# Maxima for the first attention: from stored stacked queries to a separate tile, written over the turned queries

## What was changed

The stacked queries are no longer stored or loaded. The attention gets a tile mz of two slots, zeroed once; DVE writes the maxima's parts there, PE turns it, and ACT writes three rows per half over the loaded qT, which the second scores read in place of qm. ACT copies each half by itself. In the preparation, ACT no longer waits for the store; the measuring and normalising of rows run two batches ahead, and the copies of turned rows lie between the middle parts.

```diff
@@ heads_prep
-                sp.wait_ge(low_made, (b + 1) * 2 * NB)
-                sp.dma_start(qs_d[bass.ds(b, 1)].rearrange("b p n -> (b p) n"), qs[:, :, :].rearrange("p t n -> p (t n)"))\
-                    .then_inc(qs_out, 16)
...
             tidy(pool, const)
+            root(1)
             for b in range(0, B):
-                if b + 1 < B:
-                    root(b + 1)
                 for m in range(NB):
...
+                if b + 2 < B:
+                    root(b + 2)
                 pool.wait_ge(qmid_made, (b + 1) * NB)
...
                 at_least(act, qt_mm, b * 9)
-                at_least(act, qs_out, b * 16)
...
-                if not last:
-                    copy_turned(b + 1)
                 for m in range(NB):
                     n = tiles(m)
+                    if not last and 1 <= m < 4:
+                        copy_turned(b + 1, (m - 1,))
                     act.wait_ge(rest_made, b * 2 * NB + 2 * m + 2)
...
             def step(b, par, first, last):
-                if not last:
-                    measure(dve, b + 1, 1 - par)
-                    norm(dve, b + 1, 1 - par)
+                if b + 2 < B:
+                    measure(dve, b + 2, par)
...
                     dve.tensor_copy(qT[:, u, 0:TX], ps[:, (2 * u) % 3, :].bitcast(BF16)).then_inc(qt_cp, 1)
+                    if u == 3 and b + 2 < B:
+                        norm(dve, b + 2, par)
...
+            measure(dve, 1, 1)
+            norm(dve, 1, 1)
@@ attend_heads
+    MR = 3
-        qm = nm.sb("qm", [P, 2, N], BF16)
-        qs = nm.sb("qs", [P, U, NT, P], BF16)
+        mz = nm.sb("mz", [P, 2, NT, P], BF16)
...
-                             (qs[:, u, :, :], qs_d[bi].rearrange("b p (t n) -> (b p) t n", t=NT)[:, :, u * P:(u + 1) * P]),
...
-                    pe.wait_ge(t_cp, pair * QT + n + 1)
+                    pe.wait_ge(t_cp, (pair * QT + n + 1) * 2)
...
-                        mm = pe.transpose(bank[:, t * P:(t + 1) * P], qs[:, u, t, :], eye[:, :])
+                        mm = pe.transpose(bank[:, t * P:(t + 1) * P], mz[:, u, t, :], eye[:, :])
...
-                            mm = pe.matmul(ps[:, bank + s, 0:TH], kT[half(s), u, i * P:(i + 1) * P], qm[half(s), u % 2, cols],
+                            mm = pe.matmul(ps[:, bank + s, 0:TH], kT[half(s), u, i * P:(i + 1) * P], qT[half(s), u, cols],
...
-            def turned(k, u, w):
+            def turned(k, u, w, s):
+                rows_ = slice(s * C, s * C + MR)
                 if w == 0:
-                    cp = act.activation(qm[:, u % 2, 0:TX], bank[:, :], ACT.Identity)
+                    act.activation(qT[rows_, u, 0:TX], bank[rows_, :], ACT.Identity).then_inc(t_cp, 1)
                 else:
-                    for s in range(2):
-                        cp = act.activation(qm[half(s), u % 2, TX:N], bank[half(s), s * TT:(s + 1) * TT], ACT.Identity)
-                cp.then_inc(t_cp, 1)
+                    act.activation(qT[rows_, u, TX:N], bank[rows_, s * TT:(s + 1) * TT], ACT.Identity).then_inc(t_cp, 1)
...
                                 for w in range(QT):
-                                    if cut[n % NU] <= side.index(("turn", 1, w)) < cut[n % NU + 1]:
-                                        turned(it * U + u + 1, (u + 1) % U, w)
+                                    for s in range(2):
+                                        if cut[n % NU] <= side.index(("turn", 1, w)) + s < cut[n % NU + 1]:
+                                            turned(it * U + u + 1, (u + 1) % U, w, s)
...
-                    return qs[:, u, :, :].rearrange("p t (s r) -> p t s r", r=C)[:, :, :, x]
+                    return mz[:, k % 2, :, :].rearrange("p t (s r) -> p t s r", r=C)[:, :, :, x]
```

More of the change, by code:

```diff
@@ L643, in ln_scale, with heads_prep @@
     dve.reciprocal(rstd[:, 0:n], sq[:, 0:n]).then_inc(rstd_made, 1)
-def heads_prep(nc, a, const, ps, h_in, qt_d, kt_d, qs_d, v_d, vt_d):
+def heads_prep(nc, a, const, ps, h_in, qt_d, kt_d, v_d, vt_d):
     H, D = 8, 8
@@ L677, in heads_prep @@
          rstd_made, xn_made, xt_mm, xt_cp, qkv_mm, hi_made, rest_made, qmid_made, kmid_made, low_made, qt_mm, qt_cp, kt_cp,
-         tail_cp, vt_made, q_out, k_out, vt_out, qs_out) = nm.sems(
+         tail_cp, vt_made, q_out, k_out, vt_out) = nm.sems(
             "w_in", "w_scaled", "zeroed", "ones_set", "t_in", "t_split", "consts_set", "st_made", "agg_made",
             "var_made", "tail_set", "half_set", "rstd_made", "xn_made", "xt_mm", "xt_cp", "qkv_mm", "hi_made", "rest_made",
-            "qmid_made", "kmid_made", "low_made", "qt_mm", "qt_cp", "kt_cp", "tail_cp", "vt_made", "q_out", "k_out", "vt_out",
-            "qs_out")
+            "qmid_made", "kmid_made", "low_made", "qt_mm", "qt_cp", "kt_cp", "tail_cp", "vt_made", "q_out", "k_out", "vt_out")
         h_in_s = nm.sems("h_in0", "h_in1")
@@ L700, in ready @@
         def ready(sp, b):
-            for x in (q_out, k_out, vt_out, qs_out):
+            for x in (q_out, k_out, vt_out):
                 sp.wait_ge(x, 16 * (b + 1))
@@ L748, in _, with step @@
             first_loads(sp, const)
-            def step(b, par, more):
+            sp.wait_ge(xn_made, NT)
+            load(sp, 2, 0)
+            def step(b, par):
                 if b == 3:
                     ahead(sp, const)
-                if more:
-                    sp.wait_ge(xn_made, (b + 1) * NT)
-                    load(sp, b + 2, par)
+                if b + 3 < B:
+                    sp.wait_ge(xn_made, (b + 2) * NT)
+                    load(sp, b + 3, 1 - par)
                 sp.wait_ge(hi_made, (b + 1) * NB)
@@ L769, in step @@
                 sp.dma_start(kt_d[bass.ds(b, 1)].rearrange("b u p n -> p (b u) n"), kT[:, :, :]).then_inc(k_out, 16)
-            two_ahead(sp, step)
+            for b in range(B):
+                step(b, b % 2)
         @block.gpsimd
@@ L866, in _, with copy_turned @@
             act.wait_ge(ones_set, 5)
-            def copy_turned(b):
+            def copy_turned(b, chunks=range(3)):
                 at_least(act, qkv_mm, b * NB)
-                for c in range(3):
+                for c in chunks:
                     n = min(4, NT - 4 * c) * P
@@ L976, in step @@
                     early(dve, const, "dve", b - 3)
-            by_two(dve, step)
+            measure(dve, 1, 1)
+            norm(dve, 1, 1)
+            for b in range(B):
+                step(b, b % 2, b == 0, b == B - 1)
         yield ready
@@ L1348, in attend_causal, with attend_heads @@
         yield ready
-def attend_heads(nc, a, const, ps, qt_d, kt_d, qs_d, v_d, vt_d, o_d, corner):
+def attend_heads(nc, a, const, ps, qt_d, kt_d, v_d, vt_d, o_d, corner):
     stage = "att"
@@ L1400, in attend_heads @@
         cdel = nm.sb("cdel", [P, 3, 160 * 8])
-        (set_up, mrow_set, t_in, cor_rest, cor_hi, s_mm, p_made, pv_mm, o_cp, mx_mm, mx_red, m_row, m_hi, m_r1, m_mid,
+        (set_up, mz_set, mrow_set, t_in, cor_rest, cor_hi, s_mm, p_made, pv_mm, o_cp, mx_mm, mx_red, m_row, m_hi, m_r1, m_mid,
          c_made, t_mm, t_cp) = nm.sems(
-            "set_up", "mrow_set", "t_in", "cor_rest", "cor_hi", "s_mm", "p_made", "pv_mm", "o_cp", "mx_mm", "mx_red", "m_row",
+            "set_up", "mz_set", "mrow_set", "t_in", "cor_rest", "cor_hi", "s_mm", "p_made", "pv_mm", "o_cp", "mx_mm", "mx_red", "m_row",
             "m_hi", "m_r1", "m_mid", "c_made", "t_mm", "t_cp")
@@ L1407, in attend_heads @@
         block = const["block"]
-        NL = 16 * 9
+        NL = 16 * 8
         def half(s):
@@ L1492, in _ @@
             pool.memset(qz[:, :, :], 0.0).then_inc(set_up, 1)
+            pool.memset(mz[:, :, :, :], 0.0).then_inc(mz_set, 1)
             tidy(pool, const)
@@ L1547, in turn @@
             def turn(w, u, pos):
+                u = u % 2
                 bank = ps[:, 4 + pos % MRING, :].bitcast(BF16)
@@ L1551, in turn @@
                     for t in range(FULL):
-                        mm = pe.transpose(bank[:, t * P:(t + 1) * P], qs[:, u, t, :], eye[:, :])
+                        mm = pe.transpose(bank[:, t * P:(t + 1) * P], mz[:, u, t, :], eye[:, :])
                 else:
-                    mm = pe.transpose(bank[:, 0:2 * TT], qs[0:2 * TT, u, FULL, :], eye[0:2 * TT, 0:2 * TT])
+                    mm = pe.transpose(bank[:, 0:2 * TT], mz[0:2 * TT, u, FULL, :], eye[0:2 * TT, 0:2 * TT])
                 mm.then_inc(t_mm, 1)
@@ L1591, in scores @@
                     if i is None:
-                        mm = pe.matmul(ps[0:2 * TT, bank, 0:TH], kz[:, u, :], qm[:, u % 2, cols], start=True, stop=not near)
+                        mm = pe.matmul(ps[0:2 * TT, bank, 0:TH], kz[:, u, :], qT[:, u, cols], start=True, stop=not near)
                     else:
                         for s in range(2):
-                            mm = pe.matmul(ps[:, bank + s, 0:TH], kT[half(s), u, i * P:(i + 1) * P], qm[half(s), u % 2, cols],
```

(23 more changed lines are left out.)

## What the kernel has to compute

```python
h = jnp.concatenate([h, txt], axis=1)                     # (8, 1056, 64)
h = h + _L0_attn_ref(_layernorm(h, axis=-1), ...)

def _L0_attn_ref(x, qkv_w, qkv_b, proj_w, proj_b, rpb_table):
    qkv = (x @ qkv_w + qkv_b).reshape(Bw, Nw, 3, nh, dh)
    q, k, v = (qkv[:, :, 0], qkv[:, :, 1], qkv[:, :, 2])
    attn = jnp.einsum('bnhd,bmhd->bhnm', q * scale, k)
...
    attn = jax.nn.softmax(attn + bias[None], axis=-1)
    out = jnp.einsum('bhnm,bmhd->bnhd', attn, v).reshape(Bw, Nw, Cd)
    return out @ proj_w + proj_b
```

## Baseline

| | before |
|---|---|
| median of 3 runs | 2805.91 us (2793.22 to 2813.04) |
| the profiled execution | 2807.24 us, span 2805.4 us |
| PE busy | 2508.5 us (89%) |
| DVE busy | 1976.2 us (70%) |
| ACT busy | 1523.8 us (54%) |
| DMA, mean over the span | 62 GB/s, 174.09 MB |
| exponentials of the first attention, ACT | 768 of 760 ns |
| scores of the first attention, PE | 1536 of 317 ns |
| store of the stacked queries | 8 of 1152.0 KB |
| load of the stacked queries | 32 of 288.0 KB |

### One profiled run, no edit

The page is one execution under the profiler, slowest core; times in us unless marked ns, Lnnn a source line. Parts: engine busy times, 40 slices in busy tenths (PEclk is TensorE's granted clock), DMA queues, the critical chain, the costliest instruction groups (busy, mean ns, idle before and its releaser), DMA issues. The chain is left out here.

```text
span 2805.4 us, 52471 instructions
## 1 busy us (share of the span) xinstructions
PE 2508.5 (89%) x18409; PEld 1100.5 (39%) x18456; DVE 1976.2 (70%) x5061; ACT 1523.8 (54%) x2639; POOL 400.7 (14%) x500
## 2 busy tenths in 40 slices
PE   7877558999999999998699998997679999699999
PEld 3223542333333333333433333565544444433333
DVE  6776668888888888883477776557676765366665
ACT  4323653777777777775244443325656667143443
POOL 1110210000000000003311112122100101411110
PEclk9998667999999999998699999655689999599999
DMA  2001751111111111122500001234441223701100
GB/s 84 16 16 47 252 206 43 33 48 33 48 48 33 49 39 42 48 53 48 108 18 18 18 15 28 56 83 127 156 141 62 82 62 66 149 12 31 31 21 15
DMA packets 272054, 174.09 MB, mean 62 GB/s; under 512 B 225121, under 2 KB 230050, under 8 KB 270546
## 3 DMA queue, kind: packets, MB, share of 16 engines
q1 hardware_dynamic: 258626, 142.45, 18.9%
q0 software_dynamic: 10368, 19.06, 2.2%
q10 hardware_dynamic: 2808, 9.22, 1.5%
HBM read 96.19 MB, written 74.53 MB: 61 GB/s over the span
## 5 line engine op out<-in xcount | busy, mean ns | idle before, releaser
L1711 DVE TENSOR_REDUCE att_mpart<-ps 128x1 f32<-128x512 f32 x1024 | 635.4, 683 | 82.5 <-PE ps L1531 52.5
L1679 ACT ACTIVATE att_p<-ps 128x704 f32<-128x704 f32 x768 | 543.6, 760 | 136.1 <-PE ps L1595 131.4
L1624 PE MATMUL ps<-att_p,att_v 128*9 128x352 f32 x3072 | 300.5, 462 | 0.1
L1531 PE MATMUL ps<-att_kT,att_qT 64*128 64x512 bf16 x1024 | 276.4, 386 | 20.8 <-DMA att_qz<-qt_d 8.5
L1595 PE MATMUL ps<-att_qm,att_kT 64*128 64x352 bf16 x1536 | 251.8, 317 | 10.5 <-ACT att_p L1679 8.2
L1325 DVE TENSOR_REDUCE cau_mpart<-ps 128x1 f32<-128x512 f32 (+5 forms) x384 | 193.0, 551 | 81.2 <-PE ps L1151 68.0
L2462 ACT ACTIVATE mo_act<-ps,mo_b 128x768 f32<-128x768 f32 x176 | 156.3, 901 | 132.2 <-PE ps L2344 128.7
L2615 DVE TENSOR_TENSOR mo_g<-mo_act,ps 128x768 f32<-128x768 f32 x176 | 167.3, 951 | 77.3 <-PE ps L2379 41.2
L1292 ACT ACTIVATE cau_p<-ps 128x704 f32<-128x704 f32 (+6 forms) x272 | 171.6, 660 | 82.3 <-PE ps L1210 49.6
L3014 ACT ACTIVATE mo_act<-ps 128x1024 f32<-128x1024 f32 (+1 forms) x108 | 102.9, 953 | 194.1 <-PE ps L2928 193.9
L1595 PEld LDWEIGHTS ps<-att_qm,att_kT 64*128 64x128 bf16 x1536 | 82.8, 93 | 287.6 <-issue 278.1
(11 more groups left out here) (446 smaller groups left out, 4271.7 us busy)
## 6 DMA issues: line engine op xcount, KB each, us to landing
qs_d<-pre_qs SPq DMA_DIRECT2D x8, 1152.0 KB, 4.5
att_qs<-qs_d SPq DMA_DIRECT2D x32, 288.0 KB, 4.1
qt_d<-pre_qT SPq DMA_DIRECT2D x8, 1056.0 KB, 4.4
kt_d<-pre_kT SPq DMA_DIRECT2D x8, 1056.0 KB, 7.4
att_kT<-kt_d SPq DMA_DIRECT2D x32, 264.0 KB, 2.8
att_qT<-qt_d SPq DMA_DIRECT2D x32, 264.0 KB, 3.1
cqt_d<-cpr_qT SPq DMA_DIRECT2D x8, 1056.0 KB
cau_qT<-cqt_d SPq DMA_DIRECT2D x16, 528.0 KB, 4.0
```

Source lines behind the costliest of these rows:

```text
L1531: mm = pe.matmul(ps[:, bank, :], qT[half(s), u, j * P:(j + 1) * P], kT[half(s), u, c * BANK:(c + 1) * BANK], start=True, stop=not near)
L1624: mm = pe.matmul(ps[32 * cg:32 * cg + DV, 7, 0:TH], v[:, u, i, s, :], p[:, r, s, :], start=i < 2, stop=i == FULL - 1)
L1679: e = act.activation(p[:, n % PRING, :, :], ps[:, bank:bank + 2, 0:TH], ACT.Exp)
L1711: red = dve.tensor_reduce(mpart[:, j, s, c:c + 1], ps[:, bank, :], AX.X, ALU.max)
```

## Expected

The prediction took PE to bound the attention, and ACT to set the preparation's pace after the change. From 2806 us, it took 17 off for the preparation and added 20 for the attention: 2809 us, range 2786 to 2830.

## Timing with the edit

Run time went up by 0.82%.

The changed kernel takes 2822.31 us, median of 13 runs (2816.57 to 2829.49); the kernel before, in 13 runs beside it, 2801.11 us (2791.04 to 2813.04). The ratio is 1.0082, with a 95% interval of 1.0068 to 1.0095: slower by 0.8%. The forecast was 2809 us from a base of 2806, with a range of 2786 to 2830.

A forecast was written before the change was run, and what follows sets the result against it.

The forecast's parts named there:

- PE bounds the attention: First attention: PE is busy 687.81 of 700 us at full clock, its matmuls and turns unchanged in number and size.
- the copy's length goes by its columns: Attention, ACT's copies of the turned tile: length goes by the 1024 columns, so a second copy adds about 0.9 us.
- the second copy pushes the next exponential back by 0.9 us: Attention, ACT: the next exponential moves from 614.85 to about 615.75 and ends near 616.5.
- PE loses about 0.7 us per pair: Attention: PE's second next score waits for the exponential's banks; over 31 pairs some +20 us, at most +28.
- the forecast one: Attention: PE's wait for the delayed exponential, whose banks the second next score needs; about 0.7 us in each pair.
- the preparation gives 17 us: Head preparation: 11 us over eight batches from the new order, plus ACT's single 6.3 us store wait; together about -17 us.
- 1.4 us in every batch: Head preparation: rests follow ACT's evictions sooner, the last low part ending near 308.7; 1.4 us per batch, 11 over eight.
- the 32 loads less: Attention: the 32 smaller loads lie behind PE, which bounds the stage; no term in the sum.
- the upper bound of that term: Attention: PE's loss over 31 pairs is at most 28 us, if all 0.9 us of the second copy reach PE.

## Afterwards

### Why the prediction was right in its direction and short by half in the attention

The main cause of the slower kernel is ACT's second large copy per pair of heads. The turned tile used to go to its own tile in one copy of 128x1024; now each half's three rows are copied by themselves, and 3x1024 takes as long as 128x1024 (1014 and 1017 ns). It stands at a place where ACT has no slack towards PE, and PE, which bounds the attention, lost 1.27 us per pair, 39.3 us over the stage. With that copy cut to 32 of its 1024 columns 28.6 us of the 39.3 came back, and the whole kernel took 2794.65 us, 2.5 us under the kernel before, where the changed kernel was 21.2 us above it.

- That PE bounds the attention, at full clock, with matmuls that stay the same: right. The same 3072, 1536 and 1024 matmuls are there, and only the gaps grew.
- That the copy's length goes by its columns, not its partitions: right, 1014 and 1017 ns for 3 and for 128 partitions.
- That the second copy pushes the next exponential back by 0.9 us: right as a size for the changed kernel (it starts 2.28 us after the score piece before it, and 1.35 before: 0.93).
- That PE loses about 0.7 us per pair through the scores that wait for this exponential, 20 us in all and 28 at most: this is the step that failed. It measured 1.27 us per pair and 39.3 us. Two things were missed. First, the large copy adds 1.16 us to ACT's row of copies, not 0.90, since 0.90 was the distance from the old copy to a small one. Second, the copies also release the PSUM banks of the turned tile, which PE's next pieces for the maxima need, ahead of the scores. The sum had no term for this. The last small copy now stands behind the exponential, and PE waits 0.69 us for it (20.7 us in the whole profile), and 0.27 us for the large copies (8.3 us). With the small copies moved in front of the exponential that wait went and the forecast one appeared, 0.41 us for the exponential, but the kernel did not become faster (2824.42 us, 27.3 above the kernel before): the lateness reaches PE by one way or the other.
- That the preparation gives 17 us, 11 by the new order and 6.3 by the store's wait: right as a sum, 15.7 in the profile, but not in its parts. The single wait for the store is worth 5.5 us (with the store gone and the old order kept). The order alone gave 6.1 us. The other 4.1 us came only with both. The forecast said 1.4 us in every batch; the trace has 0.73 to 0.79 us in the early ones and 2.4 and 3.6 us in the last two, where DVE also makes 3.8 us of the attention's corner. There the kernel before measures and normalises behind the corner before it makes the rests, and the changed one goes from the corner to the rests at once. The forecast did not have this, and that its sum came so close is luck.
- That the 32 loads less are worth nothing in the attention: no run isolates it. With the 32 loads gone and the large copy cut, the attention is still 10.7 us longer than before, so no gain is seen there.

So the total came 13 us above the forecast in time, and 21 us above the kernel before where 3 were forecast. The error of the one term, 20 forecast and 39.3 measured, is as large as the whole of this. Even the upper bound of that term, 28 us, was passed; the total with it would have been 2817 us. That 2822.31 us still lies in the range of 2786 to 2830 us is owed to the margin beyond that bound, and to a kernel before that took 2801.11 us beside it and not 2806.

What stays open: why 0.35 us per pair (10.7 us in all) remain with the short second copy. In that run PE still waits 0.26 us for the last small copy, and ACT's row of copies is 0.33 us longer than in the kernel before; no run takes the small copies away, or moves them while the second copy is short. Nor does a run separate what it costs that the maxima are written over the turned queries which the scores read; it can be no more than part of these 10.7 us.

### What to carry to other kernels

Writing part of the partitions did not make the copy shorter: two copies of three rows took 2.04 us, where one of 128 took 1.02. Before an engine that looks half idle (ACT, 54% busy over the span and 76% in this stage) is given a microsecond, look at the timeline at that place: here two pairs of banks were all the lead that the bounding engine had, and it paid for the whole of it. And when such a delay has two ways to the bounding engine, here a bank to be released and a result to be awaited, removing the wait that the profile names can bring nothing: here the other took over.

### What the runs showed of the hardware that was not expected

The stage after the attention's projection and experts, the linear attention, is the same code in all kernels, yet it took 171.4 us in the profiled run of the kernel before and 161.8 us in that of the changed one. Its matmuls and operations are equal in number; the granted clock, the third number from the end, is 0.60 and 0.69 of full, a mean over stretches at 1.2 and at 2.4 GHz:

```profile
1728.20:1899.60 171.40, 157.69 (x747) 102.51 (x745) 96.74 (x443) 55.62 (x143) 39.70 (x37) 0.60 0.27 65
```

```profile
1754.70:1916.50 161.80, 139.20 (x747) 92.78 (x745) 96.31 (x444) 55.45 (x143) 39.71 (x37) 0.69 0.29 69
```

The kernel before with only the new order of the preparation had 161.1 us and 0.67 there. The changed kernel with the old order had 161.6 us, the one with all four copies behind one exponential 161.5, and the one with the short second copy 164.0. So the 171.4 us go neither with the old attention nor with the old preparation, and spans of two single profiles should be compared by stage: here 17.0 us of span hid 26.7 us of effect. What set the clock apart in these runs was not tried.
